# Routing the tokens to their experts inside the cross attention, a quarter at a time

**Profile.** The page is one execution under the profiler, slowest core; times in us unless marked ns, Lnnn a source line. Parts: engine busy times, 40 slices in busy tenths (PEclk is TensorE's granted clock), DMA queues, the critical chain, the costliest instruction groups (busy, mean ns, idle before and its releaser), DMA issues. The chain is left out here.

```text
span 1715.2 us, 21896 instructions
## 1 busy us (share of the span) xinstructions
PE 1424.9 (83%) x6829; PEld 880.3 (51%) x6853; DVE 975.5 (57%) x1870; ACT 587.0 (34%) x1107; POOL 687.2 (40%) x979
## 2 busy tenths in 40 slices
PE   7999999999999797999899996767759997058950
PEld 4555555655555494445456732323534445058950
DVE  4655566655655267656461359994574654236545
ACT  3544454445444423233242150002324331046530
POOL 3787877787777705000020004554231000510026
PEclk8999999999999898999999997788989997579985
DMA  3232122212212405721000000000072202134414
GB/s 90 69 92 52 44 58 48 54 39 51 57 41 53 144 14 112 159 39 21 1 0 1 0 0 0 1 0 1 8 146 39 39 2 74 71 117 144 130 56 123
DMA packets 73611, 93.90 MB, mean 55 GB/s; under 512 B 15025, under 2 KB 50882, under 8 KB 73154
## 3 DMA queue, kind: packets, MB, share of 16 engines
q1 hardware_dynamic: 70034, 84.30, 20.3%
q0 software_dynamic: 3072, 8.39, 1.6%
q10 hardware_dynamic: 432, 0.26, 0.0%
HBM read 46.00 MB, written 16.91 MB: 37 GB/s over the span
## 5 line engine op out<-in xcount | busy, mean ns | idle before, releaser
L727 ACT ACTIVATE x_tok<-mla_banks 128x512 f32<-128x512 f32 (+3 forms) x384 | 168.7, 489 | 298.6 <-PE mla_banks L620 294.6
L502 POOL TENSOR_TENSOR mla_sums_by_key<-mla_sums_by_key,x_tok 128x512 f32<-128x512 f32 (+3 forms) x256 | 225.3, 901 | 25.1 <-POOL x_tok L479 11.8
L800 DVE TENSOR_REDUCE mla_part_max<-mla_banks 128x1 f32<-128x512 f32 (+3 forms) x256 | 132.6, 579 | 59.9 <-PE mla_banks L562 33.9
L176 POOL TENSOR_TENSOR ln_rstd<-ln_var_eps,minus_half 128x4 f32<-128x4 f32 x24 | 24.6, 1052 | 353.8 <-DVE ln_var_eps L168 353.8
L636 PE MATMUL mla_banks<-x_tok,mla_v_tok 128*64 128x512 f32 (+3 forms) x768 | 145.7, 500 | 23.3 <-POOL x_tok L479 22.2
L619 PE MATMUL mla_banks<-mla_q_split,mla_k_high 128*128 128x512 f32 (+3 forms) x384 | 147.8, 393 | 0.3
L1324 ACT ACTIVATE x_scratch<-x_banks 128x512 f32<-128x512 f32 x160 | 90.7, 600 | 137.8 <-PE x_banks L1250 108.0
L620 PE MATMUL mla_banks<-mla_q_and_shift,mla_k_low_and_one 128*128 128x512 f32 (+3 forms) x384 | 130.6, 349 | 0.0
L1726 PE MATMUL gla_acc<-gla_q_state,gla_collect 128*128 128x512 f32 x128 | 83.9, 790 | 48.1 <-POOL gla_q_state L1802 48.1
L1385 DVE TENSOR_REDUCE x_neg_max<-x_banks 128x2 f32<-128x308 f32 x256 | 106.4, 472 | 28.0 <-PE x_banks L1213 26.9
L1802 POOL TENSOR_TENSOR gla_q_state<-gla_state,gla_q_chan 128x1024 f32<-128x1024 f32 x32 | 77.1, 2410 | 110.6 <-DVE gla_state L1923 110.6
(11 more groups left out here) (281 smaller groups left out, 3151.8 us busy)
## 6 DMA issues: line engine op xcount, KB each, us to landing
mla_k_high<-mla_k_high SPq DMA_DIRECT2D x64, 128.0 KB, 2.3
mla_q_and_shift<-mla_q_split SPq DMA_DIRECT2D x64, 128.0 KB, 2.3
mla_inv_sum<-mla_inverse_sums SPq DMA_DIRECT2D x32, 256.0 KB, 3.8
x_q_stack<-x_chan_high SPq DMA_DIRECT2D x64, 128.0 KB
moe_w<-in_moe_w SPq DMA_DIRECT2D x16, 512.0 KB, 4.5
rows_by_expert<-zeros SPq DMA_DIRECT2D x10, 512.0 KB, 4.1
moe_x_expert<-rows_by_expert SPq DMA_DIRECT2D x8, 640.0 KB, 5.7
results_by_expert<-moe_y_expert SPq DMA_DIRECT2D x8, 640.0 KB, 3.7
```

What stands on the lines that cost most here:

```text
L502: nc.gpsimd.tensor_tensor(so_far, before, pT[:, slot + h, 0:n], ALU.add).then_inc(add_done, 1)
L727: nc.scalar.activation(pT[:, c % PR, 0:n], ring_t[:, c % TR, 0:n], ACT.Exp).then_inc(exp_done, 1)
L800: nc.vector.tensor_reduce(dst, side_bank(at)[:, 0:size], AX, ALU.max, negate=True).then_inc(n_free, 1)
```

**Old kernel.**

- median of 3 runs: 1716.66 us (1714.78 to 1721.36)
- profiled execution: 1716.93 us, its span 1715.2 us
- busy share: PE, DVE, ACT, POOL: 83%, 57%, 34%, 40%
- granted TensorE clock, mean: 0.919
- last copy of the cross attention ends: 1441.2 us
- first expert's products begin: 1519.55 us

**Computes.**

```python
x = _layernorm(x + _L1_xattn_ref(ctx_1024, ctx_1024, x, mask, Wv, Wk, Wq, Wo, bo))   # 16 heads, 154 keys
x = _layernorm(x + _L1_ffn_ref(x, router_w, router_b, w1, b1, w2, b2))

def _L1_ffn_ref(x, router_w, router_b, w1, b1, w2, b2):   # E = 8 experts, K = 2, D = 256, F = 512
    ...
    probs = softmax(xf @ router_w + router_b)
    topk_p, topk_i = top_k(probs, K)
    topk_p = topk_p / clip(topk_p.sum(-1), 1e-09)
    ...
    rank = jnp.arange(A) - starts[se]                      # place of a token among those of its expert
    keep = rank < cap                                      # cap = 640
    slot = jnp.where(keep, se * cap + rank, E * cap)
    buf = zeros((E * cap + 1, d)).at[slot].set(xf[st])
    h = gelu(einsum('ecd,edf->ecf', buf, w1) + b1)
    eo = einsum('ecf,efd->ecd', h, w2) + b2
    ...
    return out.at[st].add(eo_flat[slot] * w)
```

**Change tried.** The second cross attention makes the logits, the choice, the ranks and the row addresses of a quarter (512 tokens, one group) itself, as two more side uses named logits and ranks, and GpSimd sends off the quarter's rows from within it. Quarters 0, 1 and 2 do so in groups 2 and 3; quarter 3 does so behind the last group, and its eight scatters stand at the start of the expert layer. A running start (start_of) carries the counts from tile to tile in place of the scan over all tiles. In both cross attentions the output of the last two groups is taken through earlier steps. In the experts, the next expert's second matrix is rounded by ScalarE behind that expert's rows, and split by VectorE behind the last eviction, instead of both between the second half's hidden values and the evictions.

```diff
--- before.py
+++ after.py
@@ -970,6 +970,11 @@
+        self.weight = core.tile("moe_weight", [P, TOP, TILES])
+        self.to_row = core.tile("moe_to_row", [P, TOP, TILES], I32)
+        self.from_row = core.tile("moe_from_row", [P, TOP, TILES], I32)
+        self.setup, self.shifted, self.exp_done, self.chosen_done, self.rows_ready, self.scattered = (
+            core.sem("moe_" + n) for n in ("setup", "shifted", "exp_done", "chosen_done", "rows_ready", "scattered"))
...
+def scatter_rows(core, pool, g):
+    nc = core.nc
+    router = core.weights["router"]
+    pool.wait_ge(core.zeroed, 160)
+    pool.wait_ge(router.rows_ready, g + 1)
+    for t in range(g * QUARTER, (g + 1) * QUARTER):
+        for k in range(TOP):
+            nc.gpsimd.indirect_dma_start(out=core.by_expert[:, :],
+                                         out_offset=bass.IndirectOffsetOnAxis(ap=router.to_row[:, k, t:t + 1], axis=0),
+                                         in_=core.x[:, t, :], in_offset=None).then_inc(router.scattered, 16)
...
+    LATE = GROUPS - 2
+    ROUTES = name == "x1"
+
     def side(g, s):
 
         out = []
+        h = g - 1
+        chan, result, scaled = ((3, 5, 8, 11), (6, 9, 12, 14), (18, 19)) if h < LATE else ((2, 3, 4, 5), (4, 5, 6, 7), (10, 11))
+        if ROUTES and 0 <= g - 2 < LATE and s in (1, 8):
+            out.append(("logits" if s == 1 else "ranks", g - 2, None))
...
+        if g > 0 and s in result:
+            out.append(("out", h, result.index(s)))
+        if g > 0 and s in chan:
+            out.append(("y_chan", h, chan.index(s)))
+        if g > 0 and s in scaled:
+            out.append(("x_chan", h, scaled.index(s)))
+        if ROUTES and h >= LATE and s in (12, 17):
+            out.append(("logits" if s == 12 else "ranks", h, None))
...
+    def scaled_at(g, s):
+
+        return g > 0 and s == (16 if g - 1 < LATE else 9)
+
+    def chosen_at(g, s):
+
+        if ROUTES and 0 <= g - 2 < LATE and s == 3:
+            return g - 2
+        if ROUTES and g - 1 >= LATE and s == 14:
+            return g - 1
+        return None
...
+                if ROUTES and 0 <= g - 2:
+                    scatter_rows(core, pool, g - 2)
+            if ROUTES:
+                scatter_rows(core, pool, GROUPS - 2)
             quarter_power(core, pool, core.nth, GROUPS - 1)
...
+                elif what == "logits":
+                    pe.wait_ge(router.loaded, 32)
+                    pe.wait_ge(n_free, AT["x_chan", g, KT - 1] + 1)
+                    for t in range(QT):
+                        for k in range(KT):
+                            done = nc.tensor.matmul(bank[:, t * E:(t + 1) * E], core.xT[:, k, (g * QT + t) * P:(g * QT + t + 1) * P],
+                                                    router.w[:, k, :], start=(k == 0), stop=(k == KT - 1))
+                elif what == "ranks":
+                    pe.wait_ge(router.setup, 6)
+                    pe.wait_ge(router.chosen_done, g + 1)
+                    mine = chosen[:, :, :].rearrange("p t e -> p (t e)")
+                    nc.tensor.matmul(bank[:, 0:QT * E], before[:, :], mine, start=True, stop=True)
+                    done = nc.tensor.matmul(bank[:, QT * E:2 * QT * E], ones[:, :], mine, start=True, stop=True)
...
+            def route_exponentials(g):
+                act.wait_ge(router.shifted, g + 1)
+                nc.scalar.activation(prob[:, :, :], logit[:, :, :], ACT.Exp).then_inc(router.exp_done, 1)
...
+                elif what == "logits":
+                    dve.wait_ge(n_done, n + 1)
+                    nc.vector.tensor_tensor(logit[:, :, :], bank[:, 0:QT * E].rearrange("p (t e) -> p t e", e=E), per_expert(router.b),
+                                            ALU.add).then_inc(n_free, 1)
+                    dve.wait_ge(n_free, n + 1)
+                    step.after(nc.vector.tensor_reduce(per_token[0][:, :], logit[:, :, :], AX, ALU.max))
+                    nc.vector.tensor_tensor(logit[:, :, :], logit[:, :, :], per_tile(per_token[0][:, :]), ALU.subtract
+                                            ).then_inc(router.shifted, 1)
+                    return
+                elif what == "ranks":
+                    dve.wait_ge(n_done, n + 1)
+                    rank_rows(g, n, bank)
+                    return
...
+            def choose(g):
...
+                dve.wait_ge(router.exp_done, g + 1)
+                step.after(nc.vector.tensor_reduce(per_token[1][:, :], prob[:, :, :], AX, ALU.add))
+                step.after(nc.vector.reciprocal(per_token[2][:, :], per_token[1][:, :]))
+                combine(prob[:, :, :], prob[:, :, :], per_tile(per_token[2][:, :]), ALU.mult)
+                dve.wait_ge(router.setup, 6)
+                left = prob
+                for k in range(K):
+                    step.after(nc.vector.tensor_reduce(p_best[:, k, :], left[:, :, :], AX, ALU.max))
+                    combine(hit[:, k, :, :], left[:, :, :], per_tile(p_best[:, k, :]), ALU.is_equal)
+                    combine(hit[:, k, :, :], hit[:, k, :, :], per_expert(e_less8), ALU.mult)
+                    step.after(nc.vector.tensor_reduce(per_token[0][:, :], hit[:, k, :, :], AX, ALU.min))
+                    combine(best[:, k, :, :], per_expert(e_less8), per_tile(per_token[0][:, :]), ALU.is_equal)
+                    if k + 1 < K:
+                        step.after(nc.vector.scalar_tensor_tensor(rest[:, :, :], best[:, k, :, :], -2.0, left[:, :, :], ALU.mult, ALU.add))
+                        left = rest
+                nc.vector.tensor_tensor(chosen[:, :, :], best[:, 0, :, :], best[:, 1, :, :], ALU.add).then_inc(router.chosen_done, 1)
...
+            def rank_rows(g, n, bank):
...
+                for t in range(QT):
+                    combine(start_of[:, g * QT + t + 1, :], start_of[:, g * QT + t, :], totals[:, t, :], ALU.add)
+                nc.vector.tensor_tensor(rank[:, :, :], bank[:, 0:QT * E].rearrange("p (t e) -> p t e", e=E), start_of[:, tiles, :],
+                                        ALU.add).then_inc(n_free, 1)
+                dve.wait_ge(n_free, n + 1)
+                for k in range(K):
+                    combine(hit[:, k, :, :], best[:, k, :, :], rank[:, :, :], ALU.mult)
...
+                combine(router.from_row[:, :, tiles], slot[:, :, :], keep[:, :, :], ALU.mult)
+                combine(slot[:, :, :], slot[:, :, :], spare[:, :, tiles], ALU.subtract)
+                combine(slot[:, :, :], slot[:, :, :], keep[:, :, :], ALU.mult)
+                nc.vector.tensor_tensor(router.to_row[:, :, tiles], slot[:, :, :], spare[:, :, tiles], ALU.add
+                                        ).then_inc(router.rows_ready, 1)
+                combine(router.weight[:, :, tiles], router.weight[:, :, tiles], keep[:, :, :], ALU.mult)
...
-                    if g > 0 and s == 16:
+                    if scaled_at(g, s):
                         quarter_scaled(core, dve, core.nth, g - 1)
+                    if chosen_at(g, s) is not None:
+                        choose(chosen_at(g, s))
...
-            pe.wait_ge(r_loaded, 32)
-            for t in range(TILES):
-                dst = route[:, t * E:(t + 1) * E]
-                for k in range(KT):
-                    last = nc.tensor.matmul(dst, core.xT[:, k, t * P:(t + 1) * P], w_r[:, k, :], start=(k == 0), stop=(k == KT - 1))
-            last.then_inc(logits_done, 1)
...
-                    if e + 1 < E:
-                        round_weights(e + 1, q)
+                    if e + 1 < E and q == 0:
+                        round_weights(e + 1, 0)
                 if e + 1 < E:
                     for n in range(TPS):
                         round_x(e + 1, n)
+                    round_weights(e + 1, 1)
 
...
-            pool.wait_ge(routed, 2)
-            for t in range(TILES):
-                for k in range(K):
-                    nc.gpsimd.indirect_dma_start(out=core.by_expert[:, :],
-                                                 out_offset=bass.IndirectOffsetOnAxis(ap=to_row[:, k, t:t + 1], axis=0),
-                                                 in_=core.x[:, t, :], in_offset=None).then_inc(scattered, 16)
+            scatter_rows(core, pool, QUARTERS - 1)
...
-                    if e + 1 < E:
-                        split_weights(e + 1, q)
+                    if e + 1 < E and q == 0:
+                        split_weights(e + 1, 0)
...
+                if e + 1 < E:
+                    split_weights(e + 1, 1)
```

More of the change, by code:

```diff
@@ L997, in natural @@
         return [("maxima", g, (t, p)) for m in range(KT) for p in range(m * HALF, (m + 1) * HALF) for t in range(QT)]
+    LATE = GROUPS - 2
+    ROUTES = name == "x1"
     def side(g, s):
         out = []
+        h = g - 1
+        chan, result, scaled = ((3, 5, 8, 11), (6, 9, 12, 14), (18, 19)) if h < LATE else ((2, 3, 4, 5), (4, 5, 6, 7), (10, 11))
+        if ROUTES and 0 <= g - 2 < LATE and s in (1, 8):
+            out.append(("logits" if s == 1 else "ranks", g - 2, None))
```

(114 more changed lines are left out.)

**After the run.** Run time went down by 1.1%.

| | before | after |
|---|---|---|
| median | 1715.72 us (4 runs, 1712.36 to 1721.36) | 1696.24 us (4 runs, 1693.08 to 1699.18) |
| ratio | | 0.9886, 95% interval 0.9868 to 0.9903 |
| span of the profiled execution | 1715.2 us | 1694.5 us |
| group 2's bias addition to the last copy of the attention | 78.5 us | 107.5 us |
| router's products to the first expert's rows | 74.9 us | 32.4 us |

The kernel became 19.6 us faster by the ratio, half of what was forecast. The three stretches in the table hold it: -42.5, +29.0 and -9.1 us, together -22.6. What is left of the 20.7 us between the spans lies outside them: the first stretch begins 2.8 us later in this execution (1365.55 for 1362.71 us), and the part from the first gather on is 0.8 us shorter.

What follows compares the result with a forecast made beforehand. The prediction took the chain of waits as the bound, with routing and sending off holding it for 74.9 us between attention and experts. Its terms, -44 + 9 - 6 = -41 us, gave 1676 us, range 1662 to 1690 us.

Steps and rivals of the forecast that it cites:

- Routing behind the attention: Between second cross attention and experts: only a quarter of the routing stays, 31 us instead of 75, 44 us saved.
- VectorE's chain with its hand-overs: Last quarter's routing: about 35 small instructions up to the last address, 8 us, 9 us with hand-overs to TensorE and ScalarE.
- the 3 us that the forecast allowed: Behind the attention: the first experts' weights start with the last scatters and queue ahead of the rows, 3 us added.
- Three quarters under the attention: In the attention's last two groups: moving the other three quarters of the routing there costs 9 us.
- TensorE's products: In the attention's last two groups: extra products, nearly 2 us a quarter, show in full, 5 us.
- VectorE's runs of 3 to 4 us: In the attention's last two groups: the runs hold the ring of side banks, estimated at 4 us.
- VectorE's work: In the attention: the three early quarters' routing work on VectorE, 26 us.
- The forecast's slow case: In-order queues put 26 us VectorE work and 30 us scatters on the attention's path; about 1728 us; chance of slower 0.02.
- GpSimd's scatters just in time: In the attention: GpSimd sends the third quarter off just ahead of the last quarter's power, with no cost added.
- the rival explanation: In the attention: GpSimd's scatters, ahead of bias addition and powers, hold it; uncut stretch above 103 us with VectorE's routing cut; no chance given.
- The experts: In the experts: rounding of the second matrix, 1.06 us, leaves the chain; 0.85 us from each of seven, 6 us saved.

**Why the prediction was half right.**

It named the right mechanism for the gain and priced the cost of moving the work at a third.

- *Routing behind the attention, 44 us saved:* 42.5 us measured, 74.9 to 32.4 us. Inside it one piece was wrong: a quarter's logits are 16 of the 64 recorded products, not 8, and took 3.55 us instead of 1.7. VectorE's chain with its hand-overs was given 9 us and took 9.1, in part by luck, with 40 instructions for the 35 counted and shorter hand-overs. Beside the load of the first expert weights one scatter took 1.90 us instead of 0.96 and the last landing 4.01 instead of 2.41, 2.5 us together, near the 3 us that the forecast allowed; with all 32 scatters behind the attention, so that these loads were over in time, the last landing took 2.40 us.
- *Three quarters under the attention, 9 us:* this is the step that failed; the last two groups grew by 29.0 us, from 78.5 to 107.5. The forecast had 5 us for TensorE's products and 4 us for VectorE's runs of 3 to 4 us, as if the ring of three side banks, into which TensorE works ahead of VectorE, took up nearly all of them. With VectorE's choice and ranking cut from 38 instructions a quarter to 5, scatters and products kept, the stretch took 86.6 us: 20.9 us are VectorE's. With the same instructions spread between its other work it took 96.2 us: 11.3 us come from their standing in runs. So the main cause of the missing half is VectorE's routing inside the attention, 20.9 of the 29.0 us, and more than half of that comes from its unbroken runs of some 4 us in an in-order queue: TensorE stands still for up to 3 us, ScalarE for 5, and behind that the clock falls. The other 9.6 us stay open between the third quarter's run, which could not be spread, and VectorE's amount of work.
- *The clock* was no term of the sum. In the 44 us from group 2's bias addition on, in which the first quarter is routed, the granted clock was 0.92 instead of 1.00, and 1.00 again with the runs spread; in the rest of the attention it was 0.89 with the runs whole or spread, and 0.96 with the short routing. With the short routing TensorE's busy time was 77.2 us, with the full one 85.1 for the same products, at 0.98 and 0.90 of the full clock over the stretch: by this estimate about 8 of the 29 us are products at the lower clock, and they are part of the 20.9 us.
- *TensorE's products, 5 us:* mis-sized too. With the short routing the stretch stayed 8.1 us above the 78.5 and TensorE's busy time 7.2 us above its 70.0; a quarter's logits take 1.95 us and its counts some 0.7 us, where nearly 2 us a quarter were forecast.
- *VectorE's work, 26 us for three quarters:* 22.9 us more busy time (44.9 to 67.8). The size was about right; the price was not. The forecast's slow case put all of this work on the attention's path, and that is nearly what came: 20.9 us, where 4 were forecast.
- *GpSimd's scatters just in time:* nearly so. The last layer norm's power on GpSimd waited 0.7 us for them, and with all 24 moved out of the attention the stretch became 2.9 us shorter (one run). GpSimd's in-order queue, the rival explanation, carries 3 of the 29 us.
- *The experts, 6 us* from taking the second matrix's rounding and split off the path: the mechanism was right, the size 9.1 us; with the second matrix put back the experts took 144.4 us (144.3 before) for 135.2. The forecast took 0.85 us from each of seven experts; an expert's period fell by 1.30 us (17.16 to 15.86), close to the 1.36 us that TensorE idled in one.
- *Outputs taken earlier in the last groups* cost little by themselves: the first cross attention has the same steps and no routing, and from its last bias addition to its last layer norm power it took 37.05 us for 36.22.

With the runs spread the kernel took 0.9807 of the time before, some 33 us less, where 41 were forecast for the undivided runs.

**What to carry to other kernels.**

Work that moves under another stage is not free because the engine that does it has idle time: VectorE was under two thirds busy, and its runs of 4 us still stopped a TensorE that was three banks ahead. Of the 20.9 us that this work cost, 11.3 went when the same instructions were spread. Before moving a chain of small dependent instructions, count how long the neighbours can go without that engine, and cut the chain into pieces shorter than that. And look for long preparatory work that stands between two hand-overs: moving one rounding behind the next expert's rows and one split behind the last eviction gave 9 us in seven experts.

**What the runs showed of the hardware.**

In the changed kernel TensorE's granted clock was still 1.00 in a stretch of 5 us in which it waited 2.98 us at one piece and was busy for 2.02 us, and 0.66 on average in the next 5 us, in which it was busy throughout: part of these ran at the lower of its two levels, half of full speed. A product of 308 columns took 0.41 us before and 0.65 us there.

Cutting VectorE's work into quarters does not quarter it: an instruction on 128 elements took 0.29 us before and the one on 32 elements 0.19 us after, so the chain from the logits to the last address took 13.4 us for all tokens before (1455.44 to 1468.79 us) and 9.1 us for the last quarter alone after (1476.76 to 1485.89 us). The Trainium skill, on its page "VectorE: DVE Perf Modes" (section "The TRN2 errata — SBUF-src ops pay a fixed extra latency per instruction"), says that operations that read SBUF pay a fixed extra cost per instruction. The trace agrees that there is a fixed part: 96 elements more cost 0.10 us, which leaves, as an estimate, some 0.16 us of the 0.19 that do not shrink with the size.

Once a small instruction of VectorE took 1.11 us instead of 0.19, until GpSimd's bias addition had ended. Timeline of the changed kernel:

```profile
1421.07 2.38 POOL L1231 TENSOR_TENSOR x_tok<-x_tok,x_bias_out 128x1024 f32<-128x1024 f32 x1
...
1422.40 1.11 DVE L1528 TENSOR_TENSOR x_prob<-x_prob,x_per_token 128x32 f32<-128x32 f32 x1
```

It ended at 1423.51 us, GpSimd's at 1423.45. The Trainium skill's page "SBUF — State Buffer" (section "SBUF: two separate sides") calls the port that the two share an exclusive lock, which a VectorE operation with two inputs from SBUF needs against a GpSimd operation that reads SBUF; the trace agrees, and the reduction (0.17 us) and the reciprocal (0.18 us) ahead of it, with one input each, ran beside the same GpSimd operation without being held up.
